# A decoder layer with self-attention, windowed cross-attention and a top-2 expert layer: the cross keys' block-diagonal tile goes through DRAM, and GpSimd's rotary sum moves ahead of its layer-norm powers

## The edit

For cross-attention units, the block-diagonal key tile is no longer written by GpSimd. Two key blocks in DRAM are blanked once with zeros. For each cross unit two DMAs write the rotated keys onto the block diagonal in DRAM, and a third loads the whole block (128 x 896 floats) into `kbd`. For this the keys are projected one step earlier than before, one unit ahead of the queries: the context row is transposed in step u for unit u+3, the key blocks follow for unit u+3, VectorE's rotary product and GpSimd's sum (`turn`) handle queries of unit u+1 with keys of unit u+2. `turn` stands at the start of GpSimd's step, before the powers. The context's copy gets a ring of three buffers. Self-attention units keep GpSimd's product.

```diff
@@ -54,6 +54,7 @@
         slots = nc.dram_tensor("expert_slots", [SLOT_ROWS, ROW], FP32, kind="Internal").ap()
+        key_blocks = nc.dram_tensor("key_blocks", [2, P, 2 * HH * SEQ], FP32, kind="Internal").ap()
         ybuf = nc.dram_tensor("expert_out", [2 * YROWS, DIM], FP32, kind="Internal").ap()
@@ -218,6 +219,21 @@
+        def in_ctx(w):
+
+            return 2 + w % 3
+
+        def keys_loaded(w):
+
+            return 16 * ((w - PAIRS) // 2 + 1)
+
+        BLOCKS = 2 * HH * SEQ
+
+        def key_diagonal(w, h):
+
+            return bass.AP(tensor=key_blocks.tensor, offset=(w % 2 * P + HH * HD * h) * BLOCKS,
+                           ap=[[HD * BLOCKS + SEQ, HH], [BLOCKS, HD], [HH * SEQ, 2], [1, SEQ]])
+
         def value_block(par, h):
@@ -448,12 +465,28 @@
                          io["w2"].rearrange("e (c p) d -> p e c d", p=P)).then_inc(s_wff, 16)
-            with sp.Fori(1, PAIRS // 2) as i:
-                for ring in range(2):
-                    sp.wait_ge(s_xt, i * 2 + (ring + PAIRS - 1))
+            sp.wait_ge(f_set, 2)
+            for ring in range(2):
+                sp.dma_start(key_blocks[ring], y[:, 0, 0:7, :].rearrange("p n d -> p (n d)")).then_inc(s_blank, 16)
+            sp.wait_ge(s_blank, 32)
+            for u in range(PAIRS - 3, UNITS - 2):
+                w = u + 2
+                if w >= PAIRS:
+                    ring = w % 2
+                    sp.wait_ge(s_ropeq, w + (1 - PAIRS))
+                    if w >= PAIRS + 2:
+                        sp.wait_ge(s_keys[ring], keys_loaded(w - 2))
+                    for h in range(2):
+                        lanes = slice(HH * HD * h, HH * HD * (h + 1))
+                        sp.dma_start(key_diagonal(w, h), qkt[lanes, 2 + ring, :].rearrange("p (b k) -> p b k", b=2)[:, :, 0:SEQ]).then_inc(s_spread[ring], 16)
+                    sp.wait_ge(s_spread[ring], 2 * keys_loaded(w))
+                    sp.wait_ge(s_sc, w - 1)
+                    sp.dma_start(kbd[:, ring, :, :, :].rearrange("p b h k -> p (b h k)"), key_blocks[ring]).then_inc(s_keys[ring], 16)
+                n = u + 5 - PAIRS
+                if 2 <= n < PAIRS:
+                    sp.wait_ge(s_xt, u + 3)
                     for b in range(2):
-                        sp.dma_start(context[SPAD * b:SPAD * b + SEQ, ring, :],
-                                     io["ctx"][bass.ds(i * 4 + (2 * ring + b), 1), 0:SEQ, :].rearrange("o t d -> (o t) d")).then_inc(s_ctx[ring], 16)
+                        sp.dma_start(context[SPAD * b:SPAD * b + SEQ, n % 2, :], io["ctx"][2 * n + b, 0:SEQ, :]).then_inc(s_ctx[n % 2], 16)
@@ -519,7 +552,7 @@
                         last = nc.tensor.matmul(
-                            score_tile(h, b), qkt[rows_of, par, 0, SPAD * b:SPAD * (b + 1)],
+                            score_tile(h, b), qkt[rows_of, par, SPAD * b:SPAD * (b + 1)],
                             kbd[rows_of, par, b, :, :].rearrange("p h k -> p (h k)"),
@@ -540,7 +573,11 @@
                         pe.wait_ge(s_cast, 2)
-                    pe.wait_ge(s_kbd, u + 1)
+                    if in_a(r):
+                        pe.wait_ge(s_kbd, u + 1)
+                    else:
+                        pe.wait_ge(s_keys[u % 2], keys_loaded(u))
+                        pe.wait_ge(s_ropeq, u + (2 - PAIRS))
                     wait(pe, s_sub, u * 2)
@@ -588,11 +625,12 @@
                     last = nc.tensor.transpose(bank(FRONT, 0, P), xn[:, par, :], ident)
-                    if r + 2 == PAIRS:
+                    if r + 3 == PAIRS:
                         pe.wait_ge(s_wx, 16 * 2)
-                    if in_b(r + 2):
-                        pe.wait_ge(s_ctx[par], (u - (PAIRS - 2 + par)) * 16 + 32)
-                        last = nc.tensor.transpose(bank(FRONT, P, 2 * P), context[:, par, :], ident)
+                    if in_b(r + 3):
+                        n = u + 3 - PAIRS
+                        pe.wait_ge(s_ctx[n % 2], n // 2 * 32 + 32)
+                        last = nc.tensor.transpose(bank(FRONT, P, 2 * P), context[:, n % 2, :], ident)
                     last.then_inc(s_xt, 1)
@@ -621,22 +659,24 @@
                         wait(pe, s_qk, u * 2 + 4)
-                    else:
-                        pe.wait_ge(s_rope, u + (2 - PAIRS))
+                    if r + 3 > PAIRS:
+                        pe.wait_ge(s_rope, u + (3 - PAIRS))
                     if in_a(r + 2):
                         for n in range(2):
-                            last = nc.tensor.matmul(real(bank(QKV, n * P, (n + 1) * P)), wqkv[:, n * DIM:(n + 1) * DIM], real(xt[:, par, 0:P]),
+                            last = nc.tensor.matmul(real(bank(QKV, n * P, (n + 1) * P)), wqkv[:, n * DIM:(n + 1) * DIM], real(xt[:, par, :]),
                                                     start=True, stop=True)
-                    else:
-                        if r + 2 == PAIRS:
+                    blocks = range(0 if in_b(r + 2) else 2, 4 if in_b(r + 3) else 2)
+                    if len(blocks):
+                        if r + 3 == PAIRS:
                             pe.wait_ge(s_pick, 1)
-                        nc.tensor.matmul(bank(QKV), bias_rows[:, 0:DIM], bias_pick[:], start=True, stop=False, skip_group_check=True)
-                        for n in range(4):
-                            last = nc.tensor.matmul(real(bank(QKV, n * P, (n + 1) * P)), wx[:, n, :], real(xt[:, par, 0:P] if n < 2 else xt[:, par, P:2 * P]),
+                        lanes = slice(blocks[0] * P, (blocks[-1] + 1) * P)
+                        nc.tensor.matmul(bank(QKV, lanes.start, lanes.stop), bias_rows[:, 0:DIM], bias_pick[:, lanes], start=True, stop=False, skip_group_check=True)
+                        for n in blocks:
+                            last = nc.tensor.matmul(real(bank(QKV, n * P, (n + 1) * P)), wx[:, n, :], real(xt[:, par if n < 2 else in_ctx(u + 3), :]),
                                                     start=False, stop=True, skip_group_check=True)
...
                 if 0 <= r + 1 < UNITS:
-                    src, wv = (xt[:, 1 - par, 0:P], wqkv[:, 2 * DIM:3 * DIM]) if in_a(r + 1) else (xt[:, 1 - par, P:2 * P], wx[:, 4, :])
+                    src, wv = (xt[:, 1 - par, :], wqkv[:, 2 * DIM:3 * DIM]) if in_a(r + 1) else (xt[:, in_ctx(u + 1), :], wx[:, 4, :])
                     half_d = DIM // 2
@@ -741,8 +781,11 @@
                     wait(act, s_v, u + 1)
-                    n = P if in_a(r + 2) else 2 * P
-                    nc.scalar.copy(xt[:, par, 0:n], bank(FRONT, 0, n)).then_inc(s_xtc, 1)
+                    if in_b(r + 3):
+                        to = xt[:, par:in_ctx(u + 3) + 1:in_ctx(u + 3) - par, :]
+                        nc.scalar.copy(to, bank(FRONT, 0, 2 * P).rearrange("p (n t) -> p n t", n=2)).then_inc(s_xtc, 1)
+                    else:
+                        nc.scalar.copy(xt[:, par, :], bank(FRONT, 0, P)).then_inc(s_xtc, 1)
                 if 0 <= r < UNITS:
@@ -764,9 +807,9 @@
                         act.wait_ge(s_bq, 1)
-                    nc.scalar.activation(qkt[:, par, 0, :], bank(QKV, 0, P), ACT.Identity, bias=bq_scaled[:], scale=HD ** -0.5).then_inc(s_qk, 1)
+                    nc.scalar.activation(qkt[:, par, :], bank(QKV, 0, P), ACT.Identity, bias=bq_scaled[:], scale=HD ** -0.5).then_inc(s_qk, 1)
                     wait(act, s_kbd, u + 1)
-                    nc.scalar.activation(qkt[:, par, 1, :], bank(QKV, P, 2 * P), ACT.Identity, bias=cols[:, 1:2]).then_inc(s_qk, 1)
+                    nc.scalar.activation(qkt[:, 2 + par, :], bank(QKV, P, 2 * P), ACT.Identity, bias=cols[:, 1:2]).then_inc(s_qk, 1)
                 if 0 <= r < UNITS:
@@ -858,14 +901,16 @@
                 qn, qc, qs = group(u, r, R_XN), group(u, r, R_LOGIT), group(u, r, R_SLOT)
-                if in_b(r + 1):
-                    if r + 1 == PAIRS:
+                if in_b(r + 1) or in_b(r + 2):
+                    if r + 2 == PAIRS:
                         dve.wait_ge(s_late, 16)
+                        dve.wait_ge(s_qk, 2 * PAIRS)
                     dve.wait_ge(s_qkv, u + 2)
-                    wait(dve, s_ropeq, u + (1 - PAIRS))
+                    wait(dve, s_ropeq, u + (2 - PAIRS))
+                    m = slice(0 if in_b(r + 1) else 2, 4 if in_b(r + 2) else 2)
                     nc.vector.tensor_tensor(
-                        ropes[:].rearrange("p m (b t) -> p m b t", b=2), bank(QKV).rearrange("p (m b t) -> p m b t", m=4, b=2),
-                        rope.unsqueeze(2).broadcast_to([P, 4, 2, SPAD]), ALU.mult).then_inc(s_rope, 1)
+                        ropes[:, m, :].rearrange("p m (b t) -> p m b t", b=2), bank(QKV, m.start * P, m.stop * P).rearrange("p (m b t) -> p m b t", b=2, t=SPAD),
+                        rope[:, m, :].unsqueeze(2).broadcast_to([P, m.stop - m.start, 2, SPAD]), ALU.mult).then_inc(s_rope, 1)
                 if tail:
@@ -1181,22 +1226,29 @@
                 wait(pool, s_sc, u)
-                if in_b(r + 1):
```

(33 more changed lines are left out.)

## The program it belongs to

```python
# x: (32, 56, 128), ctx: (32, 1500, 128); 16 heads of 8
x = x + self_attention(layernorm(x))            # causal over the 56 positions
q = rope(layernorm(x) @ q_w.T + q_b) * 8 ** -0.5   # per head
k = rope(ctx @ k_w.T + k_b); v = ctx @ v_w.T + v_b
# a query at position p sees keys max(0, p-64)..p, so only ctx[:, 0:56] counts
x = x + softmax(q @ k.T, window) @ v @ o_w.T + o_b
logits = layernorm(x) @ gate_w + gate_b         # 8 experts
top2 = softmax(top_k(logits, 2))
x = x + sum(top2_e * (gelu(layernorm(x) @ w1_e + b1_e) @ w2_e + b2_e))
```

## Baseline

| what | value |
|---|---|
| median of 3 runs | 304.58 us |
| the profiled execution, its own time | 305.38 us |
| span of that profile | 303.7 us |
| TensorE matmul busy | 256.6 us (84%) |
| VectorE busy | 212.2 us (70%) |
| ScalarE busy | 182.5 us (60%) |
| GpSimd busy | 183.5 us (60%) |
| GpSimd, product into `kbd` (L1193), 32 times | 54.0 us, 1,688 ns each |
| load of 2,048 KB of weights, issue to landing | 9.0 us |
| HBM traffic over the span | 11.93 MB read, 5.94 MB written |
| granted TensorE clock, mean | 0.945 of full speed |

### One profiled run, no edit

How to read it: one execution, slowest core, us unless ns; L and a number is a source line. 1 busy time by engine, 2 the same in 40 slices (tenths; PEclk the granted TensorE clock), 3 DMA queues, 4 the chain that set the end, 5 groups by cost and what they waited for, 6 DMA issues and landing times. The chain is left out here.

```text
span 303.7 us, 10305 instructions
## 1 busy us (share of the span) xinstructions
PE 256.6 (84%) x3198; PEld 201.7 (66%) x3199; DVE 212.2 (70%) x774; ACT 182.5 (60%) x532; POOL 183.5 (60%) x208
## 2 busy tenths in 40 slices
PE   5979999999999998978798886776999999999200
PEld 5746666757676775756475564565998999999100
DVE  5467876776777878989798976747597566665151
ACT  1387878888766766674567485552466666667000
POOL 7679553443554645679787877553577765555351
PEclk9999999999999999999799999887899999999955
DMA  6995000000000000001010000103223222221182
GB/s 157 282 335 150 2 1 0 0 0 2 2 24 12 16 11 10 12 23 31 19 33 23 20 18 16 33 18 78 58 86 98 81 70 75 57 62 41 24 281 66
DMA packets 19196, 17.66 MB, mean 58 GB/s; under 512 B 2945, under 2 KB 14901, under 8 KB 19156
## 3 DMA queue, kind: packets, MB, share of 16 engines
q1 hardware_dynamic: 15222, 11.54, 14.2%
q0 software_dynamic: 2304, 3.98, 3.8%
q10 hardware_dynamic: 1630, 1.65, 1.8%
HBM read 11.93 MB, written 5.94 MB: 59 GB/s over the span
## 5 line engine op out<-in xcount | busy, mean ns | idle before, releaser
L1193 POOL TENSOR_TENSOR kbd<-qkt,early 128x896 f32<-128x896 f32 x32 | 54.0, 1688 | 3.7 <-ACT qkt L769 2.4
L1247 POOL DMA_INDIRECT expert_out<-outrow,dest x35 | 34.9, 997 | 22.7 <-DVE weight L1090 15.0
L1203 POOL TENSOR_TENSOR rstd<-vareps,neghalf 128x1 f32<-128x1 f32 x32 | 17.8, 557 | 49.6 <-DVE vareps L891 48.3
L724 ACT ACTIVATE probs<-shifted 128x448 f32<-128x448 f32 x64 | 36.9, 577 | 15.4 <-DVE shifted L836 14.8
L1134 POOL DMA_INDIRECT expert_slots<-rows,slot x32 | 32.3, 1009 | 21.3 <-DVE slot L979 14.6
L529 PE MATMUL ps<-early,probs 128*128 128x128 f32 x256 | 40.7, 282 | 2.5 <-ACT probs L724 2.1
L831 DVE TENSOR_REDUCE top<-ps 128x16 f32<-128x896 f32 x32 | 34.9, 1090 | 9.9 <-PE ps L521 9.7
L836 DVE TENSOR_TENSOR shifted<-ps,top 128x448 f32<-128x448 f32 x64 | 39.5, 619 | 2.0 <-DVE top L831 0.2
L805 ACT ACTIVATE hidt<-ps,w_now 128x128 f32<-128x128 f32 x140 | 40.1, 375 | 0.1
L686 PE MATMUL ps<-xgt,w_now 128*128 128x128 f32 x280 | 39.6, 286 | 0.6 <-ACT xgt L799 0.4
L729 ACT COPY pt<-ps 128x512 f32<-128x512 f32 x64 | 37.5, 585 | 4.1 <-PE ps L529 1.1
(11 more groups left out here) (180 smaller groups left out, 548.0 us busy)
## 6 DMA issues: line engine op xcount, KB each, us to landing
w<-in_w SPq DMA_DIRECT2D x1, 2048.0 KB, 9.0
later_rows<-expert_slots SPq DMA_DIRECT2D x25, 65.0 KB
context<-in_ctx SPq DMA_DIRECT2D x32, 28.0 KB
y<-expert_out SPq DMA_DIRECT2D x4, 224.0 KB
y<-expert_out ACTq DMA_DIRECT2D x4, 224.0 KB
x<-in_x SPq DMA_DIRECT2D x2, 336.0 KB
early_rows<-expert_slots SPq DMA_DIRECT2D x10, 65.0 KB, 1.9
expert_out<-outrow,dest POOLq DMA_INDIRECT x35, 2.2
```

Source lines behind the costliest of these rows:

```text
L724: nc.scalar.activation(probs[:, h, :, 0:SEQ], shifted[:, h, :, :], ACT.Exp).then_inc(s_exp, 1)
L1193: nc.gpsimd.tensor_tensor(kbd[:, 1 - par, :, :, :], keys.unsqueeze(2).broadcast_to([P, 2, HH, SEQ]), headsel.unsqueeze(1).unsqueeze(3).bro ...
L1247: nc.gpsimd.indirect_dma_start(ybuf, bass.IndirectOffsetOnAxis(ap=dest[:, n:n + 1], axis=0), outrow[:, n, :], None, bounds_check=2 * YROWS ...
```

## On the chip

The kernel now needs 3.0% less time.

The kernel takes 295.45 us (median of 4 runs, 293.6 to 297.63) against 304.66 us before (4 runs, 304.15 to 305.52): ratio 0.9698, 95% interval 0.9611 to 0.9785. The runs after lie in two groups, 293.6 and 293.9 us at a mean granted TensorE clock of 0.97, and 297.0 and 297.6 us at 0.953 and 0.940; the profiled one is of the first group (293.89 us, span 292.2 us).

The account below looks back on a forecast made before the run. TensorE was taken to bound cross-attention without router, VectorE, held up by GpSimd, the router stretch. Of 1.9 us times 7 or 8 pairs, 13 to 15 us, somewhat more than half, 8 us, counted: 296.5 us, range 291.0 to 302.0 us.

Parts of the forecast that it names:

- The main cause: Router stretch, about 112 to 185 us: GpSimd's 1.69 us key product stretches VectorE's layer-norm product from 0.34 to 1.04 us mean, delaying TensorE.
- cross steps without router: Cross-attention without router: TensorE is busy 26.45 of 27.00 us, so taking the key product from GpSimd should bring nothing.
- The size of the sum: Whole kernel: 8 us gained, somewhat more than half of 13 to 15 us of blocking.
- the time held: Router steps: an odd and an even step together lose 1.9 us of blocking, times 7 or 8 pairs, 13 to 15 us.
- how much of it counts: Router steps: TensorE idles only where these waits fall and other waits remain, so somewhat more than half counts: 8 us.
- Even and odd steps count alike: Router step pairs: 1.22 + 0.68 us lost; even steps delay TensorE's chain, odd ones VectorE's later work and TensorE's next layer.
- the sum in front of the powers: Start of GpSimd's step: the early sum moves the powers by at most its 0.7 us, with room to their use.
- The new path: Keys through DRAM: two small writes and a 458 KB load take 7 to 9 us, against two steps of 10.8 us or more.
- The fear of TensorE waiting for keys: Cross units: DMA passes exceed two 5.4 us steps, TensorE waits in most of 16 units, kernel about 312 us; slower overall: 0.11.

## Review

### Why the prediction was right, and where steps of it were off

The forecast was 296.5 us with a range of 291 to 302; measured were 295.45 us, from 304.66.

**The main cause was named rightly: GpSimd's key product held VectorE up, and VectorE's delay reached TensorE.** VectorE's layer-norm product took 1.04 us on average while the router ran, and 0.34 us with GpSimd's product gone. With a product of the same shape put back, unused, and the keys still coming by DMA, the kernel took 302.15 us (ratio 0.993, interval 0.9896 to 0.9963), 6.7 us more than the changed kernel. With nearly the same GpSimd time spent in small powers, beside which the layer-norm product took 0.34 us, it took 297.72 us (ratio 0.9787, interval 0.9732 to 0.9843, which overlaps the 0.9611 to 0.9785 of the change). So GpSimd's load alone isn't the cost. Being held is.

The Trainium skill, SBUF — State Buffer, section Who interferes with whom, says that VectorE and GpSimd share a pair of SBUF ports, that a `tensor_scalar` can enter a mode that needs it, and that the form which also writes its accumulator doesn't. The traces agree: the plain form took up to 1.42 us beside a 1.68 us product, the accumulator's form 0.40 us. The same section of the Trainium skill also says that whichever of the two engines issues first gets the pair for its whole instruction. There the traces differ from case to case, and the measurement decides: layer-norm products that ran beside GpSimd's 0.54 us powers on one element per lane took 0.34 us, as when free, while a VectorE operation on two elements per lane took 0.78 us instead of 0.17 beside a 0.73 us power on two.

**That cross steps without router gain nothing: right.** TensorE bounds them, and they are 5.42 us long in both kernels with GpSimd's work there halved.

**The size of the sum: 8 us forecast, 9.2 us measured, and partly by luck, since two of its terms were off in opposite ways.** The first is the time held. I had put it at 1.9 us times 7 or 8 pairs of steps, 13 to 15 us. But the layer-norm product runs only nine times while the router works, and its excess over 0.34 us adds up to 6.3 us there, and one addition on two elements was held for another 0.7 us in the last even step. The second is how much of it counts. I had taken somewhat more than half, and it was nearly all: an even step grew by about what VectorE was held in it and in the odd step before it. "Held" below is the excess of the operations that were seen to be held: the layer-norm product over 0.34 us, `vareps` on two elements over 0.17 us, and the addition (`gapsum`) over 0.16 us. "Longer" is against the same step of the changed kernel. All in us:

| even step | old kernel: held, longer | product put back: held, longer | small powers: held, longer |
|---|---|---|---|
| 20 | 0.70, 0.69 | 0.02, 0.03 | 0.00, 0.01 |
| 22 | 0.90, 0.92 | 0.02, 0.00 | 0.00, 0.00 |
| 24 | 2.09, 2.11 | 1.75, 1.70 | 0.00, -0.05 |
| 26 | 0.69, 0.37 | 1.19, 1.20 | 0.18, 0.16 |
| 28 | 1.90, 1.93 | 1.43, 1.45 | 0.61, 0.65 |
| 30 | 0.71, 1.09 | 0.84, 0.81 | 0.34, 0.36 |
| sum | 6.99, 7.11 | 5.25, 5.19 | 1.13, 1.13 |

This is a reading of the traces, one profiled execution each, and steps 26 and 30 of the old kernel fit it less well. It covers 7.1 of the 9.1 us by which the stage with the router became shorter (76.19 to 67.05 us). Of the rest 1.3 us went with TensorE's clock, and 0.65 us is step 29, in which no keys are left to project; the changed kernel had started step 20 0.76 us later.

**Even and odd steps count alike.** A hold of 1.1 us in an odd step doesn't lengthen that step. It makes VectorE late for the next one, which grows from 6.9 to over 8 us. With products only in the five odd router steps the stage was 4.1 us longer than in the changed kernel, with all sixteen 5.2 us. There, with the sum first, most of the holding lies in odd steps. In the old kernel it was about even: 2.8 us in odd steps and 4.2 us in even ones.

**The step that was mis-sized: the sum in front of the powers.** I had allowed it only to move the powers by 0.7 us, with no gain. Moved alone in the old kernel it gave 2.7 us (301.93 us, ratio 0.9887, interval 0.9843 to 0.993). About 1.6 us of that lies in two even steps, 20 and 22, in which the key product then came early enough to leave the layer-norm product nearly free (0.36 us instead of 1.04 and 1.03). Another 1.3 us is step 25, where the old kernel's clock fell and this one's did not. In the new kernel the sum's place is worth nothing that these runs resolve (297.12 against 295.45 us with overlapping intervals, and 67.00 against 67.05 us for the stage). The two parts of the change attack the same wait, so their gains don't add. Nor is the DMA path a gain of its own: with the keys by DMA, the sum first and an unused product the kernel took 302.15 us, with the sum first and the real product 301.93 us.

**The new path: right, and a little faster than thought.** I put it at 7 to 9 us. It takes 6.8 us from the sum to the tile's landing, and is ready 4.4 us before the scores. The fear of TensorE waiting for keys did not come true. The extra 7.3 MB read hide behind the steps.

**Left out of the prediction: TensorE's clock.** In the old kernel TensorE was busy only 1.43 of the 3 us from 145 us on. From 148 to 151 us the granted clock was 0.54, near the lower of its two levels (1.2 GHz); eight score products took 1.71 us together instead of 0.92, and the step 6.86 instead of 5.57 us. The changed kernel's clock was full throughout that stage. It isn't settled that the change caused this: with the product put back TensorE was busy 1.65 of the 3 us before the same step, and its clock stayed full. Behind the attention the two profiles differ once more: from 200 to 240 us the clock was 0.87 before and 1.00 after, and from the scores of step 31 to the end the changed kernel took 3.1 us less. That part isn't settled as an effect of the change either, since the same changed kernel ran at 293.6 and at 297.6 us with mean clocks of 0.97 and 0.94. What the step table shows without it is 8.4 us by the start of step 31.

### What to carry to other kernels

When one engine's short operations last several times their least duration, look at what another engine runs in exactly that time: here a 1.69 us GpSimd product turned a 0.34 us operation of VectorE into 1.0 to 1.7 us, with no wait shown in the profile. Ask of such an operation not how often it runs but what it meets: five of sixteen cost four fifths of what all cost in the stage. Where the held engine leads the chain, add up the excess of its operations over their free duration: here that sum, 7.0 us, was nearly the gain of the even steps, 7.1 us. A path through DRAM of 6.8 us is a cheap way out if its result isn't needed for two steps; moving the operation away from its victim is a cheaper one, and gave 2.7 us here, but it helped only in two steps, and about half of it went with the clock.

### What the runs showed that I had not expected

- A hold moves on. With VectorE's layer-norm product in a form that ran freely beside GpSimd's product (0.40 us), an addition on two elements behind it took 1.06 us instead of 0.15 us, and the kernel stayed at 303.39 us.
- The profile counts a hold as busy time of the engine that is held. VectorE's busy time fell by 8.1 us (212.2 to 204.1 us) though it does the same work; 6.3 us of it are the layer-norm product's excess while the router ran.
- Small operations can be held by small ones: an operation of VectorE on two elements per lane took 0.78 us instead of 0.17 beside a 0.73 us power of GpSimd.
- One unchanged kernel has groups of times that go with the granted clock: 293.6 and 293.9 us at 0.97, 297.0 and 297.6 us at 0.953 and 0.94.
